# Post-LN attention and feed-forward layer: fewer, larger weight and activation loads in earlier slots, P transposed by the DMA from block 9, groups and feed-forward at other slots

### Which function is being tuned?

```python
q = x @ Wq + bq; k = x @ Wk + bk; v = x @ Wv + bv
kp, vp = pad(k, 128, 128), pad(v, 128, 128)          # along the sequence
idx = arange(s)[:, None] + arange(256)[None, :]      # 256 keys for each query
scores = einsum('bgrsd,bgswd->bgrsw', qg, kp[:, :, idx])
attn = softmax(scores) @ window(vp)
x = layernorm(x + attn @ Wo + bo)
x_prev = concat([0, x[:, :-1, :]], axis=1)
xr = mu_r * x + (1 - mu_r) * x_prev
xk = mu_k * x + (1 - mu_k) * x_prev
out = sigmoid(xr @ W_r) * (square(relu(xk @ W_k)) @ W_v)
x = layernorm(x + out)
```

### What does the change do?

Weights and x are laid out so that one load carries twice the bytes: x in two pieces a group and each 1024 x 1024 weight in four. Those left after the start are issued at slots 8 to 35 of a table instead of slots 12 to 59, three slots of four. P is transposed on TensorE for blocks 0 to 8 (not 0 to 17), and by DMA for the rest. Groups 2, 3 and 4 start at slots 20, 34 and 46 (not 22, 36 and 48), and the feed-forward part at 58 (not 62), so the list of slots is four shorter. The mixing for the last pass computes its xk chunks four to a slot instead of two.

```diff
-F0 = 62
+F0 = 58
-GSLOT = (None, 4, 22, 36, 48)
-BT = 18
+GSLOT = (None, 4, 20, 34, 46)
+BT = 9
...
+def plan_loads():
+
+    order = [("x", 2, j) for j in range(2)] + [("kf", 0, j) for j in range(4)] + [("r", 0, 0)]
+    order += [("x", 3, j) for j in range(2)] + [("r", 0, j) for j in range(1, 4)] + [("vf", 0, j) for j in range(4)]
+    at = (8, 9, 10, 12, 13, 14, 16, 17, 18, 25, 26, 27, 29, 30, 31, 35)
+    slots = dict(zip(at, order))
+    slots.update({33: ("x", 4, 0), 34: ("x", 4, 1)})
+    return slots
...
-            slots.setdefault(n + 1 + c // 2, []).append(("k", h, c))
+            slots.setdefault(n + 1 + (c // 2 if h < NH - 1 else c // 4), []).append(("k", h, c))
...
-    xt_in = [dram("xt%d" % g, [4, 128, 2, XW[g]]) for g in range(5)]
+    xt_in = [dram("xt%d" % g, [2, 128, 4, XW[g]]) for g in range(5)]
...
-    wo_in = dram("wo", [KC, 128, D])
+    wo_in = dram("wo", [4, 128, 2, D])
...
-    xt = bufx
+
+    xt = [bufx[:, g % 2, :, :].rearrange("p a b -> p (a b)")[:, 0:KC * XW[g]].rearrange("p (a b) -> p a b", b=XW[g])
+          for g in range(5)]
...
-            e.dma_start(xt[:, g % 2, 2 * j:2 * j + 2, 0:XW[g]], xt_in[g].ap()[j]).then_inc(d_xt[g], 16)
+            e.dma_start(xt[g][:, 4 * j:4 * j + 4, :], xt_in[g].ap()[j]).then_inc(d_xt[g], 16)
...
-        def wo_piece(c):
-            e.dma_start(w16o[:, c, :], wo_in.ap()[c]).then_inc(d_wo, 16)
+        def wo_piece(j):
+            e.dma_start(w16o[:, 2 * j:2 * j + 2, :], wo_in.ap()[j]).then_inc(d_wo, 16)
+
+        def wkf_piece(j):
+            e.dma_start(w16kf[:, 2 * j:2 * j + 2, :], wkf_in.ap()[j]).then_inc(d_wkf, 16)
...
-        for j in range(4):
+        for j in range(2):
             x_piece(0, j)
...
-        for c in range(2):
-            wo_piece(c)
+        wo_piece(0)
         e.wait_ge(d_wq[3], 16)
-        for c in range(2, 5):
-            wo_piece(c)
-        e.wait_ge(d_xt[1], 64)
-        for c in range(5, 8):
-            wo_piece(c)
+        wo_piece(1)
+        e.wait_ge(d_xt[1], 32)
+        wo_piece(2)
+        wo_piece(3)
...
-            piece = 3 * ((n - 12) // 4) + (n - 12) % 4 if n >= 12 and (n - 12) % 4 < 3 else -1
-            if 0 <= piece < 36:
+            if n in LOADS:
+                kind, g, j = LOADS[n]
                 e.wait_ge(s_ex, n)
...
+                if kind == "x":
+                    if j == 0:
+                        e.wait_ge(s_mm, INDEX[("q", g - 2, 7)] + 1)
+                    x_piece(g, j)
+                elif kind == "kf":
+                    wkf_piece(j)
+                elif kind == "r":
+                    wr_piece(j)
+                else:
+                    wvf_piece(j)
```

More of the change, by code:

```diff
@@ L108, in plan_rows @@
     return sq1, y, sq2, fin
+def plan_loads():
[5 more added lines that the diff above has]
+    return slots
+LOADS = plan_loads()
 BY_ACT = "KVqkrT"
@@ L165, in build_nc @@
     wv_in = dram("wv", [128, KC, 128])
-    wo_in = dram("wo", [KC, 128, D])
-    wr_in = dram("wr", [KC, 128, D])
-    wkf_in = dram("wkf", [KC, 128, D])
-    wvf_in = dram("wvf", [KC, 128, D])
+    wo_in = dram("wo", [4, 128, 2, D])
+    wr_in = dram("wr", [4, 128, 2, D])
+    wkf_in = dram("wkf", [4, 128, 2, D])
+    wvf_in = dram("wvf", [4, 128, 2, D])
     cols_in = dram("cols", [128, 32])
@@ L305, in unit @@
                 if kind == "K":
-                    e.wait_ge(d_xt[a], 64)
+                    e.wait_ge(d_xt[a], 32)
                 if a == 0:
@@ L309, in unit @@
                 for kc in range(KC):
-                    mm = e.matmul(pm[:, bank, 0:XW[a]], w[:, kc, :], xt[:, a % 2, kc, 0:XW[a]],
+                    mm = e.matmul(pm[:, bank, 0:XW[a]], w[:, kc, :], xt[a][:, kc, :],
                                   start=(kc == 0), stop=(kc == KC - 1))
@@ L317, in unit @@
                                   wq[b // 2][:, kc, 128 * (b % 2):128 * (b % 2) + 128],
-                                  xt[:, a % 2, kc, QLO[a]:QHI[a]],
+                                  xt[a][:, kc, QLO[a]:QHI[a]],
                                   start=(kc == 0), stop=(kc == KC - 1))
@@ L325, in unit @@
                 if a == 0 and b == 0:
-                    e.wait_ge(d_wo, 128)
+                    e.wait_ge(d_wo, 64)
                 for kc in range(KC):
@@ L333, in unit @@
                 if a == 0 and b == 0:
-                    e.wait_ge(d_wkf, 128)
+                    e.wait_ge(d_wkf, 64)
                 for j in range(2):
@@ L345, in unit @@
                 if a == 0 and b == 0:
-                    e.wait_ge(d_wr, 128)
+                    e.wait_ge(d_wr, 64)
                 for kc in range(KC):
@@ L355, in unit @@
                 if a == 0 and b == 0:
-                    e.wait_ge(d_wvf, 128)
+                    e.wait_ge(d_wvf, 64)
                 for kc in range(KC):
@@ L707, in add_xres, with wr_piece, wvf_piece @@
                         accum_op=ALU.add).then_inc(d_xres[tau % 2], 16)
-        def wo_piece(c):
-            e.dma_start(w16o[:, c, :], wo_in.ap()[c]).then_inc(d_wo, 16)
+        def wo_piece(j):
+            e.dma_start(w16o[:, 2 * j:2 * j + 2, :], wo_in.ap()[j]).then_inc(d_wo, 16)
+        def wkf_piece(j):
+            e.dma_start(w16kf[:, 2 * j:2 * j + 2, :], wkf_in.ap()[j]).then_inc(d_wkf, 16)
+        def wr_piece(j):
+            e.dma_start(w16r[:, 2 * j:2 * j + 2, :], wr_in.ap()[j]).then_inc(d_wr, 16)
+        def wvf_piece(j):
+            e.dma_start(w16vf[:, 2 * j:2 * j + 2, :], wvf_in.ap()[j]).then_inc(d_wvf, 16)
         e.dma_start(w16k[:, :, :], wk_in.ap()).then_inc(d_wk, 16)
-        for j in range(4):
+        for j in range(2):
             x_piece(0, j)
@@ L719, in gpsimd @@
         wq_piece(1)
-        e.wait_ge(d_xt[0], 64)
+        e.wait_ge(d_xt[0], 32)
         wq_piece(2)
@@ L907, in _by_chunks @@
 def _by_chunks(w):
-    return np.ascontiguousarray(w.reshape(KC, 128, w.shape[1]))
+    return np.ascontiguousarray(w.reshape(4, 2, 128, w.shape[1]).transpose(0, 2, 1, 3))
 def _rows_first(w):
@@ L962, in _host_inputs @@
         for g in range(5):
-            xg = xT[:, :, XO[g]:XO[g] + XW[g]].reshape(128, 4, 2, XW[g])
+            xg = xT[:, :, XO[g]:XO[g] + XW[g]].reshape(128, 2, 4, XW[g])
             m["xt%d" % g] = np.ascontiguousarray(xg.transpose(1, 0, 2, 3))
```

### Where does the old version spend its time?

The page is one execution under the profiler, slowest core; times in us unless marked ns, Lnnn a source line. Parts: engine busy times, 40 slices in busy tenths (PEclk is TensorE's granted clock), DMA queues, the critical chain, the costliest instruction groups (busy, mean ns, idle before and its releaser), DMA issues.

```text
span 477.1 us, 10456 instructions; the slowest of 8 cores (473.8 to 477.1 us)
## 1 busy us (share of the span) xinstructions
PE 421.1 (88%) x3018; PEld 219.3 (46%) x3018; DVE 315.6 (66%) x795; ACT 331.2 (69%) x849; POOL 116.7 (24%) x266
## 2 busy tenths in 40 slices
PE   0669997899899898899998999998999899999990
PEld 0444443444454455464454455454446345465640
DVE  0055575756655697686897798888798787454622
ACT  1356875959785959686759679859769859737543
POOL 4321113323232223201022123124115022222302
PEclk9988998999989999999999999999999999999997
DMA  8999844889895797332156948677776956702022
GB/s 100 166 167 205 141 72 52 143 146 151 139 153 94 114 146 129 57 90 46 43 102 142 192 99 168 168 106 165 149 144 105 197 105 124 181 3 94 16 90 88
DMA packets 74519, 57.15 MB, mean 120 GB/s; under 512 B 59360, under 2 KB 61536, under 8 KB 74464
## 3 DMA queue, kind: packets, MB, share of 16 engines
q0 software_dynamic: 12112, 24.88, 34.6%
q1 hardware_dynamic: 62352, 31.61, 29.0%
HBM read 49.76 MB, written 8.39 MB: 122 GB/s over the span
## 4 chain that ended last, share of the span: by engine, by line
PE 64%; ACT 13%; DVE 8%; issue 8%; DMA 3%; POOL 1%; ACTq 0%; DVEq 0%; POOLq 0%
PE pm L328 13%; PE pm L348 10%; PE pm L316 10%; PE pm L358 8%; PE pm L338 7%; ACT p L422 6%; PE po L383 5%; PE psc L271 4%; DVE nmax L575 4%; PE pm L295 3%; DMA bufq<-wq 2%; PE pm L310 2%; DVE p L587 1%; ACT ao L480 1%; PE psc L277 1%
## 5 line engine op out<-in xcount | busy, mean ns | idle before, releaser
L422 ACT ACTIVATE p<-psc,nmax 128x320 bf16<-128x320 f32 x264 | 139.1, 543 | 82.8 <-DVE nmax L575 81.2
L575 DVE TENSOR_REDUCE nmax<-psc 128x2 f32<-128x640 f32 x132 | 108.0, 820 | 70.9 <-PE psc L277 70.4
L328 PE MATMUL pm<-w16o,ao 128*128 128x512 bf16 x272 | 65.8, 385 | 2.7 <-ACT ao L480 1.3
L587 DVE TENSOR_SCALAR p<-p,rall 128x320 bf16<-128x320 bf16 x264 | 62.7, 300 | 7.5 <-DVE rall L580 0.5
L316 PE MATMUL pm<-bufx,bufq 128*128 128x512 bf16 (+2 forms) x320 | 63.8, 343 | 3.7 <-DMA bufq<-wq 3.3
L338 PE MATMUL pm<-bufx,w16kf 128*128 128x256 bf16 x512 | 61.4, 276 | 1.0 <-ACT pt L436 1.0
L358 PE MATMUL pm<-w16vf,bufq 128*128 128x512 bf16 x256 | 59.4, 379 | 0.8 <-ACT pt L436 0.8
L348 PE MATMUL pm<-w16r,bufx 128*128 128x512 bf16 x256 | 59.4, 380 | 0.6 <-ACT pt L436 0.6
L422 ACT ACTIVATION_READ_ACCUMULATOR p<-psc,nmax 128x1 f32 x264 | 57.7, 219 | 0.0
L338 PEld LDWEIGHTS pm<-bufx,w16kf 128*128 128x128 bf16 x512 | 49.3, 99 | 11.4 <-issue 3.9
L271 PE MATMUL psc<-k,qy 64*128 64x320 bf16 x264 | 41.3, 309 | 13.2 <-ACT p L422 10.0
(11 more groups left out here) (82 smaller groups left out, 553.7 us busy)
## 6 DMA issues: line engine op xcount, KB each, us to landing
zx<-bo SPq DMA_DIRECT2D x17, 512.0 KB, 5.7
zx<-xres POOLq DMA_DIRECT2D x17, 512.0 KB, 5.9
out<-zb SPq DMA_DIRECT2D x15, 512.0 KB, 2.7
bufx<-xt POOLq DMA_DIRECT2D x12, 256.0 KB, 8.1
bufq<-wq POOLq DMA_DIRECT2D x4, 512.0 KB, 9.3
w16o<-wo POOLq DMA_DIRECT2D x8, 256.0 KB, 13.2
w16kf<-wkf POOLq DMA_DIRECT2D x8, 256.0 KB, 5.2
w16r<-wr POOLq DMA_DIRECT2D x8, 256.0 KB, 6.3
```

The source lines that it names most:

```text
L328: mm = e.matmul(pm[:, bank, :], ao[:, a % 2, kc, :], w16o[:, kc, 512 * b:512 * b + 512], start=(kc == 0), stop=(kc == KC - 1))
L422: a = e.activation(p16[:, b % 2, j // 2, g, j % 2, :], psc[:, 2 * (n % 2) + g, 0:320], AF.Exp, bias=nmax[:, n % 4, g:g + 1], accum_out=sal ...
L575: e.tensor_reduce(nmax[:, n % 4, :], psc[:, 2 * (n % 2):2 * (n % 2) + 2, 0:320], mybir.AxisListType.X, ALU.max, negate=True).then_inc(s_mx, 1)
L587: t = e.tensor_scalar(part, part, rall[:, b % 2, r:r + 1], None, ALU.mult)
```

### How fast was the old version?

| | us |
|---|---|
| time, median of 3 runs (lowest to highest) | 482.24 (479.33 to 484.19) |
| time of the profiled execution | 478.71 |
| its span, slowest core (all cores) | 477.1 (473.8 to 477.1) |
| TensorE matmul busy | 421.1 (88%) |
| ScalarE busy | 331.2 (69%) |
| VectorE busy | 315.6 (66%) |
| share of the chain that ended last: PE, ACT, DVE, issue, DMA | 64%, 13%, 8%, 8%, 3% |

### Faster or slower?

Run time went down by 1.2%.

The kernel after takes 475.3 us at the median of 4 runs (473.77 to 476.11), against 480.9 us of before; the ratio is 0.9876, with a 95% interval of 0.9831 to 0.9921. That is 6 us less (480.9 x 0.0124), about half of the 13 us that were forecast.

The account below looks back on a forecast made before the run. TensorE was taken as the bound where the change acts, busy 83.0 of 90 us from 135 to 225 us. From 482.2 us, 12 for transposes and 1 for feed-forward came off, loads zero: 469 us, range 462 to 477.

Parts of the forecast that it names:

- 12 us for the transposes taken off TensorE: Blocks 9 to 17, 135 to 225 us: 180 fewer TensorE matmuls save 16.4 us, of which 12 us come back.
- 1 us for the earlier feed-forward part: Feed-forward starting four slots earlier moves TensorE's work into room left by the missing transposes; counted as 1 us.
- nothing for the loads: Same bytes in fewer pieces raise the DMA share before slot 36, already 0.72 to 0.82 before 195 us; counted as zero.
- 16.4 us of matmul time: TensorE busy time saved by 180 fewer matmuls, half of the 360 that cost 32.9 us in nine blocks.
- an allowance for waits: Less dense stretches leave room to waits between scores, maximum and exponentials, so 12 of 16.4 us come back.
- the strongest way to no gain: Loads in 28 slots delay zx; VectorE holds output projection PSUM banks, DMA transposes slow: 483 us; within 1% given 0.13.
- the new transposes start after the last load: DMA share falls to 0.32 once loads are over, and the added DMA transposes begin only then; nothing counted.
- 3.4 us of landing: 18 new DMA transposes land in 3.4 us median, 6.3 at most, hidden by issue some 11 us before the V product.

### Why the forecast had the sign right and the size wrong

The forecast was 469 us, in a range of 462 to 477; 475.3 us were measured. It counted 12 us for the transposes taken off TensorE, 1 us for the earlier feed-forward part and nothing for the loads.

The main cause of the gain is what was named: the transposes of nine blocks left TensorE. With them alone put back on TensorE the kernel took 490.3 us, 11.6 us more than the changed kernel by the ratios to the kernel before (1.0118 against 0.9876) and 15.0 us more by the times. The term was 12 us, from 16.4 us of matmul time less an allowance for waits that was an estimate and that no run separates.

The main cause of the shortfall is the term that was set to zero: "The loads move the same bytes in fewer pieces ... I count nothing for that." With the transposes put back, so that only the packed loads, the slots and the last pass's mixing differ from before, the kernel took 1.2% more than before (5.7 us by the ratio, 9.4 us by the times). Either way the two halves leave the 6 us measured: 11.6 gained and 5.7 lost, or 15.0 and 9.4. Two runs tie the loss to the loads. The place is slots 36 to 48, 39.1 us instead of 34.3 at the median core. The path runs from a bias load that lands after 18.5 us, through the loading queue that stands at its wait for 18.6 us, to LayerNorm statistics that come late, ScalarE idle for 4.9 us, the exponentials behind it and TensorE. With that one wait moved three slots back and every load kept, those slots took 33.1 us, 6.0 less; with six of the loads spread out they took 33.1 us as well. The ratios of these two kernels (0.979 and 0.975) point the same way, but each rests on two executions and its interval overlaps with that of the changed kernel, so the 6 us are shown for the stretch and not for the whole time.

The danger itself had been put down as the strongest way to no gain: loads pressed into 28 slots that delay the residual rows. The loads were late as it said. The rest of it was partly off. The way to TensorE was not the PSUM banks of the output projection but the in-order loading queue; only where that wait was moved back did VectorE stop for the residual rows, for 14.0 us on one core and 6.2 us on another. And the transposes hardly slowed down beside the loads (7.4 us for the slowest at the median core, 7.5 before), since most of them came after the loads. Not all did: the forecast has the new transposes start after the last load, but on seven of eight cores the delayed last piece of W_v was issued 5 to 8 us after the first of them. A row that could have given the loads' term a price was there before the change. The wait for the bias load was already the longest idle of the GpSimd queue, 109.0 us in total, and the loads behind it in the same queue could only get closer when packed. The group of the residual loads, from the page of the kernel before (busy us, mean ns | idle us before them and what ended it):

```profile
L706 POOL DMA_DIRECT2D zx<-xres x17 | 15.7, 922 | 110.5 <-DMA zx<-bo 109.0
```

One step of the forecast was right by luck. It took 3.4 us of landing from transposes that all ran after the last weight load, and held the landing hidden. With the old load schedule the same transposes landed after up to 19.4 us and gained only 0.6% (ratio 0.9937); with the old loads and the new slots TensorE waited 12.6 us for them on the slowest core, and nothing was gained (1.004). The price of 3.4 us holds because most of the loads were out of the way, which the forecast did not count as part of what the loads bring. The packing is thus both: it costs 5 to 6 us in slots 36 to 48 and lets the transposes earn their 12 or more. It need not be as tight as it was: with five loads of 512 KB left beside the transposes six of eight cores kept nearly all of the gain in slots 48 to 72, and one lost 17 us in slots 48 to 60.

The term of 1 us for the earlier feed-forward part measured as nothing: 7.3 us less at the end, 7.7 more in the slots that took the work up. Undoing the earlier slots left the ratio at 0.986 against 0.988.

The share of the clock is small but real. TensorE's records show two levels, 2.4 and 1.2 GHz. The stretches at 1.2 GHz before the last 40 us add up to 17.1 us at the median core, against 6.8 before; at half speed that is at most 5 us more of lost TensorE time ((17.1 - 6.8) / 2). They follow idle time of TensorE, as the one at 150 us does, so they are taken as part of the cost of the stops; no run here separates the two.

The Trainium skill, page "DMA: Bandwidth & Descriptors", section "Issuing engines are not separate DMA queues", says that transfers started by different engines run on the same 16 DMA engines and interleave. The traces agree: beside packed loads issued by GpSimd the slowest bias load, issued by SyncE, took 19.6 us at the median core, and 10.9 us with six of those loads spread out.

### What carries over to other kernels?

When loads are packed closer, look at every queue that waits for a transfer in the middle of its list, and at what else stands behind that wait: small statistics behind it can stop the whole pipeline. Take a DMA's landing time from a stretch with the traffic it will have, not from a quiet one. Where two parts of a change depend on each other, undoing each alone says more than either term of the sum: here the change without its transposes lost 5.7 us, the transposes alone gained 3 us, and all together gained 6.

### What did the runs show of the hardware?

A DMA transpose of half a block, 3.3 us at the least, took 20.3 us beside six loads of 256 KB that convert to bf16 and left within 8 us. It took up to 22.9 us in a stretch in which one such load of 512 KB also took 22.3 us, and 14.3 us on a core whose weight loads had all landed; what slowed these two down is open. A bias load of 512 KB, 4.7 us at the median on core 7 of the kernel after, took 18.5 us there beside the packed loads and up to 21.4 us on the other cores. The order within one issuing queue also made bunches out of loads that were planned a slot or two apart: after a wait of 16.9 us, six loads and the residual load left within 9 us. Of eight cores that run the same program, one fell out of this pattern by a few microseconds of landing time (12.7 us instead of 18 to 21) and ended 7.6 to 14.1 us before the others.
